# Three reordered waits in a four-layer attention and mixture kernel: POOL's root ahead of its powers, tokens turned a pair later, one wait moved to the bank that needs it

**Profile.** How to read it: one execution, slowest core, us unless ns; L and a number is a source line. 1 busy time by engine, 2 the same in 40 slices (tenths; PEclk the granted TensorE clock), 3 DMA queues, 4 the chain that set the end, 5 groups by cost and what they waited for, 6 DMA issues and landing times. The chain is left out here.

```text
span 1111.6 us, 26624 instructions
## 1 busy us (share of the span) xinstructions
PE 992.2 (89%) x10022; PEld 772.6 (70%) x10022; DVE 730.2 (66%) x2289; ACT 663.8 (60%) x1344; POOL 107.5 (10%) x161
## 2 busy tenths in 40 slices
PE   5999999999999999998888878889999688878998
PEld 2577567657766778997555556679999455556998
DVE  3587367648745875666989996654433799995332
ACT  1467267536735763344889886254444689985443
POOL 2030002003000001000111003211110110000000
PEclk9999999999999999999889999899999699999999
DMA  5240000000000000001512100000001421110000
GB/s 156 55 144 2 1 2 1 2 1 2 2 1 1 3 1 29 1 1 48 174 48 55 46 20 1 1 1 1 1 1 43 129 52 46 48 34 2 5 6 10
DMA packets 38140, 32.73 MB, mean 29 GB/s; under 512 B 11175, under 2 KB 29822, under 8 KB 37886
## 3 DMA queue, kind: packets, MB, share of 16 engines
q1 hardware_dynamic: 38014, 31.03, 10.2%
HBM read 17.89 MB, written 0.52 MB: 17 GB/s over the span
## 5 line engine op out<-in xcount | busy, mean ns | idle before, releaser
L1245 ACT ACTIVATE prob<-prob,negmax 128x512 f32<-128x512 f32 x256 | 171.6, 722 | 18.2 <-DVE negmax L1638 17.9
L1559 DVE CUSTOM_DVE_ANT_0 prob<-ps,bias 128x768 f32<-128x768 f32 x128 | 121.3, 952 | 44.4 <-PE ps L681 44.2
L1081 PEld LDWEIGHTS ps<-big,vals 128*128 128x128 f32 x1184 | 145.1, 192 | 6.3 <-DVE vals L1928 2.2
L1081 PE MATMUL ps<-big,vals 128*128 128x128 f32 x1184 | 146.4, 275 | 1.5 <-DVE vals L1928 1.4
L1436 ACT ACTIVATE vals<-ps,bup_f 128x256 f32<-128x256 f32 x224 | 97.0, 473 | 66.4 <-PE ps L1043 65.9
L1638 DVE CUSTOM_DVE_ANT_0 prob<-ps,bias 128x512 f32<-128x512 f32 x192 | 124.7, 687 | 14.7 <-PE ps L766 11.6
L1194 ACT ACTIVATE prob<-prob,negmax 128x768 f32<-128x768 f32 x128 | 120.0, 937 | 10.3 <-DVE negmax L1559 4.0
L766 PE MATMUL ps<-kst,qst_m 64*128 64x512 f32 x256 | 68.5, 521 | 49.0 <-DVE negmax L1638 39.6
L1043 PE MATMUL ps<-xnT,big 128*128 128x256 f32 x448 | 106.7, 384 | 0.0
L681 PE MATMUL ps<-keysT,qm 64*128 64x512 f32 (+1 forms) x512 | 98.8, 502 | 7.3 <-DVE qm L1544 3.1
L718 PE MATMUL ps<-probT,vals 128*64 128x128 f32 x1536 | 98.0, 277 | 2.8 <-DVE probT L1567 2.8
(11 more groups left out here) (211 smaller groups left out, 1480.0 us busy)
## 6 DMA issues: line engine op xcount, KB each, us to landing
kst<-k_parts SPq DMA_DIRECT2D x128, 64.0 KB, 2.1
qst_m<-q_parts SPq DMA_DIRECT2D x256, 16.0 KB, 1.8
big<-in_L_ffn_We_dram SPq DMA_DIRECT2D x2, 1024.0 KB, 7.2
big<-in_L_ffn_W_dram SPq DMA_DIRECT2D x2, 1024.0 KB, 8.6
ctx_tok<-in_ctx_dram SPq DMA_DIRECT2D x4, 256.0 KB, 3.2
wkv<-in_L_xattn_Wkv_dram SPq DMA_DIRECT2D x1, 1024.0 KB, 5.0
big<-in_L_ffn_We_dram SPq DMA_DIRECT2D x8, 128.0 KB, 5.5
big<-in_L_ffn_rw_dram SPq DMA_DIRECT2D x1, 1024.0 KB, 5.6
```

Source lines behind the costliest of these rows:

```text
L1081: m = mm(ps[:, 4 + n % 2, P * k:P * k + P], hT[:, u % 8 // 2, u % 2, P * k:P * k + P], w_dn[t][:, e, c, :], start=(c == 0), stop=(c == nch ...
L1245: f(p, p, ACT.Exp, bias=negmax[:, u % 32:u % 32 + 1], scale=-1.0).then_inc(s[t + "_exped"], 1)
L1559: v.tensor_tensor_reduce(out=prob[:, u % 4, 0:nk], in0=sc, in1=bias0[:], scale=-scale, scalar=NEVER, op0=ALU.add, op1=ALU.min, accum_out=n ...
```

**Timings so far.**

- median of 3 runs: 1112.18 us (1112.07 to 1113.1)
- the profiled execution, its own time: 1113.42 us
- its span in the profile: 1111.6 us
- mean granted clock of TensorE: 0.978
- busy: TensorE (PE): 992.2 us, 89%
- busy: VectorE (DVE): 730.2 us, 66%
- busy: ScalarE (ACT): 663.8 us, 60%
- busy: GpSimd (POOL): 107.5 us, 10%

**Task.**

```python
x = x + _L0_xattn_ref(ctx_1024, _layernorm(x), mask_BxS2_bk0, L0_xattn_g1, ...)   # 16 heads of 64, keys from context and tokens
x = x + _L0_ffn_ref(_layernorm(x), ...)
x = x + _L1_xattn_ref(_layernorm(x), ctx_1024, ctx_1024, ...)
x = x + _L1_ffn_ref(_layernorm(x), ...)                                           # the second mixture
x = x + _L2_xattn_ref(ctx_1024, _layernorm(x), L2_xattn_Wq)
...
def _L0_xattn_ref(x, latents, ...):      # x is the context, latents are the tokens
    xn = layer_norm(x, g1, b1)
    ln_lat = layer_norm(latents, g2, b2)
    q = ln_lat @ Wq
    kv = jnp.concatenate([xn, ln_lat], axis=1) @ Wkv
    ...
def _L1_ffn_ref(X, ...):                 # 8 experts of 64, two for each token, and one shared
    shared = jax.nn.silu(X @ sW1 + sb1) @ sW2 + sb2
    logits = jnp.einsum('btd,ed->bte', X, routing_W) + expert_bias
    activation = jnp.sqrt(jax.nn.softplus(logits))
    top_vals, top_idx = jax.lax.top_k(activation, K)
    combine = jnp.sum(jax.nn.one_hot(top_idx, E) * top_vals[..., None], axis=-2)
    ...
```

**Patch.** On POOL the power of elements 2 and 3 of f1 no longer stands behind the root of (f1, 3) but behind the root of (a2, 0), which was next. On TensorE the turning of the context and that of the tokens become two functions: in a0 the context is still turned at pair 8, the tokens (and for the element behind the last one the tokens of f0) at pair 9; ScalarE's copy of them goes from pair 9 to pair 10. The wait for the sum into `X` moves from the start of the second group of projections to the first query, which writes bank 6.

```diff
@@ GpSimd, ready_next
-                if t == "f1" and r % 2:
-
-                    pool.wait_ge(s["f1_r_mid"], r // 2 + 1)
-                    for e in (r - 1, r):
+                if (t, r) in (("f1", 1), ("a2", 0)):
+
+                    b = 0 if t == "f1" else 1
+                    pool.wait_ge(s["f1_r_mid"], b + 1)
+                    for e in (2 * b, 2 * b + 1):
                         nc.gpsimd.tensor_tensor(root1[:, e], sum1[:, e], pos_half[:], ALU.pow).then_inc(s["f1_r_pool"], 1)
@@ TensorE
+            def turn_context(t, r):
+
+                if t == "a0":
+                    for k in range(CT):
+                        pe.wait_ge(s["normed"], before(t, r, "normed") + k + 1)
+                        tr(ps[:, 7, P * k:P * k + P], nrm[:, k, :], ident[:]).then_inc(s["xT"], 1)
+
             def turn_x(t, r, first=False):
                 ready, seen = before(t, r, "normed"), before(t, r, "xnT")
                 if t == "a0":
-                    for k in range(CT):
-                        pe.wait_ge(s["normed"], ready + k + 1)
-                        tr(ps[:, 7, P * k:P * k + P], nrm[:, k, :], ident[:]).then_inc(s["xT"], 1)
                     ready += CT + NT
                     pe.wait_ge(s["xnT"], seen + 1)
@@ TensorE, projections
                 jobs = proj_jobs()
-                if part == 1 and nth(t, r):
-
-                    pe.wait_ge(s["x_done"], before(t, r, "x_done"))
                 for kind, j in proj_order(part):
                     if kind == "q":
+                        if j == 0 and nth(t, r):
+
+                            pe.wait_ge(s["x_done"], before(t, r, "x_done"))
@@ TensorE, attention_pairs
                     if m == 8:
+                        turn_context(*after)
+                    if m == 9:
                         turn_x(*after)
@@ TensorE, ahead of the first element
+            turn_context(*RUNS[0])
             turn_x(*RUNS[0], first=True)
@@ ScalarE, attention_pairs
-                    if m == 9:
+                    if m == 10:
                         ready_tokens(*after)
```

**Outcome.** Change in run time: -0.93%.

The changed kernel takes 1102.28 us (median of 7 runs, 1098.06 to 1104.75) against 1111.36 us for the kernel before (7 runs, 1110.03 to 1113.1). The ratio is 0.9907, 95% interval 0.9893 to 0.9922: 10.3 us less (8.7 to 11.9). The profiled execution took 1102.28 us, its span is 1100.5 us (1111.6 before), and the mean granted clock is 0.978 in both. TensorE is busy for almost as long as before (991.8 and 992.2 us), so of the 11.1 us by which the span is shorter 10.7 us are idle time of TensorE. The lines of the changed kernel's program stand up to eight lower in the file (L607 becomes L612, L918 becomes L925, L1856 becomes L1864).

What follows compares the result with a forecast made beforehand. Where the change acts, three waits of TensorE, each ending on another engine, were taken to bound the kernel. The terms 5.0 + 3.8 + 1.7 = 10.5 us gave about 1101.7 us; predicted 1101.8 us, range 1099.8 to 1105.0.

Steps and rivals of the forecast that it cites:

- POOL's root: Second mixture: root put ahead of the powers is done before VectorE asks; TensorE's 4.66 us wait goes, 5.0 us gained.
- the cap: Second mixture: powers still end near 698.95 us, so the weights made from them move up by at most 5.3 us.
- The turned tokens: First attention: three TensorE waits for the context's eviction go, since it is long done a pair later; 3.8 us.
- a few tenths: First attention: possible cost of ScalarE's copy of the tokens moving a pair as well.
- The wait at the bank: First attention: three TensorE waits for the last sum into X go, as first projections write free banks; 1.7 us.
- The way to the other side: Second mixture: VectorE waits for powers, TensorE pauses, products run slowly for 25 us; costs 16 us, about 1117; slower 0.02.

**Why the prediction was right.**

**The main cause is that seven waits of TensorE are gone: one behind POOL, worth 5.58 us in its own stretch, three for an eviction and three for the sum into `X`.** The forecast was 1101.8 us, a gain of 10.5 us; the measured median is 1102.28 us, 10.3 us less by the ratio 0.9907. With POOL's order alone changed the kernel took 5.8 us less, with the tokens turned a pair later alone 3.6 us less, and with the wait moved to the first query alone 2.8 us less. The three add up to 12.2 us, which agrees with 10.3 us (8.7 to 11.9) within the intervals of the three. That the totals differ by only 0.2 us has luck in it. Read between marks in the traces the parts sum to some 11.5 us (5.58 us in the mixture, 4.75 us in elements 1 to 3 of the first attention, and about 1.2 us of the wait in element 0), against 10.5 us forecast: two terms were too small and one a little too large.

**POOL's root, forecast at 5.0 us: right in kind, 0.6 us short.** In the second mixture POOL took two powers for routing weights ahead of the inverse root that normalizes the next attention's tokens; the change puts the root first. The step was that the root is then ready before VectorE asks for it, and that the powers then cap the gain at 5.3 us. VectorE's 6.87 us and TensorE's 4.66 us of waiting are gone, and VectorE now waits 0.86 us for the powers: the cap was met. Between the statistics (the normalization's first step) of the tokens of element 0 and of element 1, which both kernels have, 16.37 us became 10.79 us, 5.58 us less. From the start of the powers to the weights made of them it was 11.06 us (693.19 to 704.25) and is 5.89 us (688.72 to 694.61), 5.17 us less. The other 0.41 us come behind the weights, where the cap says nothing: from there to the next statistics it was 3.04 us (to 707.29) and is 2.63 us (to 697.24), where the first products still ran at the low clock before. TensorE's busy time, the granted clock and DMA in stretches of the kernel before show it:

```profile
690.00:695.80 5.80, 3.58 (x24) 1.00 0.00 1
695.80:700.40 4.60, 0.00 (x1) 0.77 0.00 0
700.40:705.00 4.60, 4.53 (x18) 0.50 0.00 0
705.00:710.00 5.00, 5.00 (x36) 0.99 0.02 3
```

With no product from 695.8 to 700.4 us the granted clock falls, the next 4.6 us run at 0.50 (1.2 GHz), and then it is back at 0.99 (2.4 GHz, but for the first moments). In the changed kernel it stays at 1.00 through the whole stretch. The Trainium skill, page "TensorE: Matmul & The Clock Gate", Part 1, section "What's actually happening", says that the throttled clock is the default and that activity releases it; these rows agree, 0.50 behind the pause and 0.99 once products had run again. A stretch at the end of this document, where the clock fell while TensorE was busy, is not explained by that.

**The turned tokens, forecast at 3.8 us: the pauses came back, and the last element lost a little.** In the first attention TensorE turns the next element's tokens between two of the 16 pairs of units, and three times it waited there for an eviction; the change turns them a pair later. The step was that the eviction is then long done. It is: the three waits of up to 1.3 us are gone, and the elements with a pause gain about 1.2 to 1.35 us each. What was not in the sum is the last element, which had no pause: there the transposition cost 0.16 us at the end of pair 8, where it filled a gap in part, and costs 0.46 us at the end of pair 9, so that the element is 0.33 us longer. The forecast put "a few tenths" down to ScalarE's copy. The size was right and the cause was not: the loss is in the pair that holds TensorE's transposition, and the pair behind the copy is not longer than its neighbours.

**The wait at the bank, forecast at 1.7 us: too small by 1 us.** Before the next element's projections TensorE waited for the last sum into `X`; the change moves that wait to the query, which alone needs it. The step was to add up TensorE's idle time in the list of waits (three times 0.6 us). With this wait moved alone the distances from one element's sum to the next fell by 0.84, 0.99 and 0.86 us. Without the wait the projection starts 0.16 us ahead of the end that the profile gives for the output products, which the idle time can't show; with the 0.58 us that makes 0.74 us. Its first four products then take 1.88 us in place of 1.98 us, which makes 0.84 us.

**The way to the other side, forecast at 1117 us, began to happen and stayed small.** It had VectorE wait for the powers instead, TensorE pause behind it, and the rest of the mixture, 25 us, run at the low clock. VectorE does wait for the powers at the weights, and TensorE pauses there, but for 1.03 us, at a granted clock of 1.00. Its price was also too high. With two more powers on POOL ahead of the two, in the changed kernel, the pause was 6.56 us, and in that kernel the clock in stretches reads:

```profile
693.40:699.90 6.50, 0.01 (x1) 0.68 0.00 0
699.90:706.30 6.40, 6.33 (x26) 0.52 0.01 3
706.30:711.00 4.70, 4.70 (x33) 1.00 0.00 0
```

The low clock lasted for some 6 us of products, not for the 25 us of the mixture; that kernel as a whole took 1108.05 us and was still faster than the one before (ratio 0.996).

**What the end time does not show exactly.** Between the end of the first attention and the second mixture, where the change does nothing, the traces of the six kernels differ: from the last sum of the first attention to the first sum of the mixture they read 253.33 us before, 255.26 us in the changed kernel, and 252.40 to 254.51 us in the four experiments. The changed kernel and the one with two more powers have the same program in that stretch, and read 255.26 and 252.61 us. So nearly 3 us of scatter lie there that the change did not make; its cause was not traced. The seven runs of the changed kernel spread by 6.7 us, the fastest at a mean granted clock of 0.981, the slowest at 0.975. Single spans (11.1 us apart here) are no measure of parts of 2 or 3 us; the marks inside one stretch, and the repeated runs, are.

**What to carry to other kernels.**

Where an engine serves two consumers in fixed order, put the request that an in-order chain needs next ahead of the one that is needed later: here 0.71 us of root stood behind 5.76 us of powers, and moving it gave 5.8 us, until the powers themselves became the last to end. A wait belongs at the first instruction that touches what it protects, and work that waits for a neighbour's eviction can go one step later. Price such a move in its own stretch between two marks that both kernels have, and ask at the new place too what the moved work costs: in the last element one end of a pair took it for 0.16 us, the next for 0.46 us.

**What the runs showed of the hardware that was not expected.**

- Taking away a wait of 0.58 us brought the next products 0.74 us nearer to the start of the ones ahead, and the products after those 0.84 us. The profile draws the unhindered products 0.16 us into the end of the ones ahead.
- After a pause of 4.66 us TensorE ran at the half clock for 4.6 us, after one of 6.56 us for some 6 us; a pause of 1.03 us in the changed kernel left it at 1.00. But a pause that long is not always what comes first: in the kernel with two more powers the clock also fell in the mixture at 678.6 us, with TensorE busy and no idle time longer than 1.02 us ahead of it from 660 us on (time, busy time and granted clock below). What caused that is open.

```profile
678.60:682.20 3.60, 3.60 (x17) 0.53 0.00 0
```

- On POOL a power over 128x16 values takes 2.9 us (5.76 us for two), over 128x2 values 0.71 us.
